# A softmax-weighted sum over a graph: pairs of groups on two engines, five groups of eight turned by TensorE, and three 256-column matmuls a tile

**Profiler page.** How to read it: one execution, slowest core, us unless ns; L and a number is a source line. 1 busy time by engine, 2 the same in 40 slices (tenths; PEclk the granted TensorE clock), 3 DMA queues, 4 the chain that set the end, 5 groups by cost and what they waited for, 6 DMA issues and landing times. The chain is left out here.

```text
span 3352.2 us, 51323 instructions
## 1 busy us (share of the span) xinstructions
PE 3063.2 (91%) x16644; PEld 2234.7 (67%) x16644; DVE 2453.7 (73%) x4415; ACT 2128.7 (64%) x2225; POOL 1804.2 (54%) x1078
## 2 busy tenths in 40 slices
PE   0798989899989898989899799999999999999998
PEld 0565555555555555555555588888888888888887
DVE  7999999899989998989998574455555445454444
ACT  5888888888888888888888454334344444444343
POOL 4999999999999999999998000000000000000000
PEclk9999999999999999999999899999999999999999
DMA  6899999999999999999998665555555555555553
GB/s 240 210 246 232 244 233 242 230 245 232 236 232 242 231 244 223 245 230 244 236 247 196 221 244 194 197 210 195 198 201 199 195 196 200 195 194 190 200 201 120
DMA packets 667782, 730.07 MB, mean 218 GB/s; under 512 B 551856, under 2 KB 601456, under 8 KB 601456
## 3 DMA queue, kind: packets, MB, share of 16 engines
q1 hardware_dynamic: 667504, 726.54, 75.2%
HBM read 575.28 MB, written 16.94 MB: 177 GB/s over the span
## 5 line engine op out<-in xcount | busy, mean ns | idle before, releaser
L570 PE MATMUL acc<-x_parts,wT_hi 128*128 128x512 f16 x4096 | 1378.2, 386 | 168.9 <-DMA wT_lo<-logits 148.8
L304 POOL TENSOR_TENSOR logits<-logits,scores 128x1024 f32<-128x1024 f32 x512 | 1215.5, 2399 | 95.8 <-ACT logits L339 72.8
L856 DVE TENSOR_TENSOR edges_lo<-edges,edges_hi 128x1024 fp32r<-128x1024 f32 x512 | 627.9, 1226 | 689.8 <-ACT edges_hi L779 688.8
L573 PE MATMUL acc<-x_parts,wT_lo 128*128 128x256 f16 x4096 | 1131.1, 276 | 0.6 <-issue 0.6
L779 ACT ACTIVATE edges_hi<-edges 128x1024 fp32r<-128x1024 f32 x512 | 543.0, 1061 | 853.9 <-PE a_acc L962 825.2
L570 PEld LDWEIGHTS acc<-x_parts,wT_hi 128*128 128x128 f16 x4096 | 405.7, 99 | 668.3 <-DMA wT_lo<-logits 174.8
L956 PE MATMUL a_acc<-edges_hi,support 128*128 128x512 f32 x2048 | 800.9, 391 | 20.4 <-DVE support L848 20.4
L959 PE MATMUL a_acc<-edges_lo,support 128*128 128x512 f32 x2048 | 797.7, 390 | 0.0
L962 PE MATMUL a_acc<-edges_hi,support 128*128 128x512 f32 x2048 | 797.6, 389 | 0.0
L748 POOL MEMSET passed<- 128x1 f16 x240 | 24.9, 104 | 1288.9 <-DMA edges<-in_adj_turned 1288.9
L439 DVE TENSOR_SCALAR absent<-logits 128x1024 f32<-128x1024 f32 x512 | 626.7, 1224 | 49.2 <-issue 31.4
(11 more groups left out here) (77 smaller groups left out, 1354.9 us busy)
## 6 DMA issues: line engine op xcount, KB each, us to landing
logits<-in_adj SPq DMA_DIRECT2D x256, 1024.0 KB, 5.3
edges<-in_adj_turned SPq DMA_DIRECT2D x256, 1024.0 KB, 4.6
y_rows<-y SPq DMA_DIRECT2D x64, 130.0 KB, 5.0
y_in<-y_rows SPq DMA_DIRECT2D x16, 520.0 KB, 3.9
x_again<-y_rows SPq DMA_DIRECT2D x16, 520.0 KB, 5.5
logits<-in_x SPq DMA_DIRECT2D x4, 2048.0 KB, 17.4
y<-in_x SPq DMA_DIRECT2D x64, 128.0 KB, 5.0
out<-y SPq DMA_DIRECT2D x16, 512.0 KB, 3.0
```

The source lines that it names most:

```text
L304: pool.tensor_tensor(chunk(o + 1, k), chunk(o, k), scores[:, k * GROUP:(k + 1) * GROUP], ALU.mult).then_inc(scaled, 1)
L570: pe.matmul(acc[off % 2][:, :], wT_hi[:, k % RING, tile], x_parts[:, j, :, :].rearrange("p a d -> p (a d)"), start=(j == 0), stop=(j == NB ...
L573: mm = pe.matmul(acc[off % 2][:, D:2 * D], wT_lo[:, k % RING, tile], x_parts[:, j, 0, :], start=False, stop=(j == NB - 1), skip_group_chec ...
L856: dve.tensor_tensor(low[:, k % RING, :], edges[:, k // 2 % PLACES, k % 2 * GROUP:(k % 2 + 1) * GROUP], high[:, k % RING, :].bitcast(F32), ...
```

**Old kernel.**

- time, median of 3 runs: 3352.33 us (3350.54 to 3353.3)
- profiled execution: 3353.98 us, span 3352.2 us
- PE busy: 3063.2 us (91%)
- DVE busy: 2453.7 us (73%)
- ACT busy: 2128.7 us (64%)
- POOL busy: 1804.2 us (54%)
- DMA: 730.07 MB

**Reference program.**

```python
# attention layer
scores  = x @ H_v                              # 8192
logits  = where(adj != 0, adj * scores[None, :], lowest)
e       = where(adj != 0, exp(logits - rowmax(logits)), 0)
weights = e / rowsum(e)
x = layernorm(x + weights @ x)
# convolution layer
A = adj + eye;  d = rowsum(A) ** -0.5
x = layernorm(x + relu((d[:, None] * A * d[None, :]) @ (x @ W.T)))
```

**Modification.** Group 7 of each block is now turned by PE too, so PE turns five groups (`BY_PE`) and DMA three (`BY_DMA`). The turned parts stand in two separate rings, three places for PE's and two for DMA's, in place of one ring of four. POOL's scaling and DVE's marking and masking treat two groups (2048 columns) in one instruction. The marker takes twice the PSUM, so `turned` has one buffer in place of two. Several distances ahead move by one step. PE computes high by high, high by low and low by high as three matmuls of 256 columns that add into the same 256 columns, and DVE adds one product to the residual in place of two.

```diff
-    LOAD_AHEAD, SUM_AHEAD, SCALE_AHEAD, MASK_AHEAD = 20, 17, 16, 15
-    EXP_AHEAD, HIGH_AHEAD, LOW_AHEAD, DMA_AHEAD, PE_AHEAD, PSUM_LOW_AHEAD = 6, 5, 4, 3, 3, 2
-    HIGHS = 3
+    LOAD_AHEAD, SUM_AHEAD, SCALE_AHEAD, MASK_AHEAD = 21, 18, 17, 15
+    EXP_AHEAD, HIGH_AHEAD, LOW_AHEAD, DMA_AHEAD, PE_AHEAD, PSUM_LOW_AHEAD = 6, 6, 5, 4, 3, 3
+    BY_PE, BY_DMA = [0, 2, 4, 6, 7], [1, 3, 5]
+    PE_PLACES, DMA_PLACES = 3, 2
...
-        high = sb("high", [P, HIGHS, GROUP], F16)
-        wT_hi = sb("wT_hi", [P, RING, GROUP], F16)
-        wT_lo = sb("wT_lo", [P, RING, GROUP], F16)
+        high = sb("high", [P, len(BY_DMA), GROUP], F16)
+        dma_hi = sb("dma_hi", [P, DMA_PLACES, GROUP], F16)
+        dma_lo = sb("dma_lo", [P, DMA_PLACES, GROUP], F16)
+        pe_hi = sb("pe_hi", [P, PE_PLACES, GROUP], F16)
+        pe_lo = sb("pe_lo", [P, PE_PLACES, GROUP], F16)
...
-        turned = [ctx.enter_context(nc.psum_tensor(f"turned{i}", [P, GROUP], F32)) for i in range(2)]
+        turned = ctx.enter_context(nc.psum_tensor("turned", [P, GROUP], F32))
         acc = [ctx.enter_context(nc.psum_tensor(f"acc{i}", [P, 2 * D], F32)) for i in range(2)]
-        absent = ctx.enter_context(nc.psum_tensor("absent", [P, GROUP], F32))
+        absent = ctx.enter_context(nc.psum_tensor("absent", [P, 2 * GROUP], F32))
...
+        def dma_place(off, k):
+
+            return dma_piece(0, off, k) % DMA_PLACES
+
+        def pe_place(off, k):
+
+            return pe_piece(0, off, k) % PE_PLACES
+
+        def await_place(eng, r, off, k, kinds, places):
+
+            i = kinds.index(k) - places
+            back, i = divmod(i, len(kinds))
+            if not static_below(r, number(r, off) + back, 0):
+                eng.wait_ge(multiplied, STEPS * number(r, off + back) + kinds[i] + 1)
+                return True
...
             def turn(r, off, k):
-                sp.wait_ge(low_ready, PAIRS * number(r, off) + k // 2 + 1)
+                sp.wait_ge(low_ready, dma_piece(r, off, k) + 1)
                 sp.sem_inc(carried, 1)
-                g = STEPS * number(r, off) + k
-                if not static_below(r, g, RING):
-                    sp.wait_ge(multiplied, g - RING + 1)
+                if await_place(sp, r, off, k, BY_DMA, DMA_PLACES):
                     sp.sem_inc(carried, 1)
-                for to, of in ((wT_hi, high_place(off, k)), (wT_lo, low_place(off, k))):
-                    sp.dma_start_transpose(to[:, k % RING, :].rearrange("p (t i) -> p t i", i=P), of
-                                           ).then_inc(dma_turned[k % RING], 16)
+                u = dma_place(off, k)
+                for to, of in ((dma_hi, high_place(off, k)), (dma_lo, low_place(off, k))):
+                    sp.dma_start_transpose(to[:, u, :].rearrange("p (t i) -> p t i", i=P), of
+                                           ).then_inc(dma_turned[u], 16)
...
+            def scale(r, off, t, o, k):
+                if t is not None and o == 0:
                     pool.wait_ge(scores_in[k // 2], 16)
-                if t is not None and t < 0:
+                if t is not None and o < 2:
                     pool.wait_ge(x_low, 2 * o + k // PAIRS + 1)
-                elif k % 2 == 0:
-                    pool.wait_ge(pe_turned, PAIRS * number(r, off) + k // 2 + 1)
                 else:
-                    await_dma_turned(pool, r, off, k)
+                    last = max(i for i in BY_PE if i <= k + 1)
+                    pool.wait_ge(pe_turned, pe_piece(r, o - 2, last) + 1)
+                    if k + 1 in BY_DMA:
+                        await_dma_turned(pool, r, o - 2, k + 1)
                 pool.wait_ge(adj_summed, PAIRS * number(r, o) + k // 2 + 1)
-                pool.tensor_tensor(chunk(o + 1, k), chunk(o, k), scores[:, k * GROUP:(k + 1) * GROUP],
-                                   ALU.mult).then_inc(scaled, 1)
+                pool.tensor_tensor(chunk(o + 1, k, 2), chunk(o, k, 2),
+                                   scores[:, k * GROUP:(k + 2) * GROUP], ALU.mult).then_inc(scaled, 1)
...
-                g = STEPS * number(r, off) + k
-                if k % 2 == 0:
-                    dve.wait_ge(adj_summed, PAIRS * number(r, off) + k // 2 + 1)
-                if not static_below(r, g, 1):
-                    dve.wait_ge(masked, g)
-                dve.tensor_scalar(absent[:, :], chunk(off, k), 0.0, MASKED, ALU.is_equal, ALU.mult
+                m = PAIRS * number(r, off) + k // 2
+                dve.wait_ge(adj_summed, m + 1)
+                if not static_below(r, m, 1):
+                    dve.wait_ge(masked, m)
+                dve.tensor_scalar(absent[:, :], chunk(off, k, 2), 0.0, MASKED, ALU.is_equal, ALU.mult
                                   ).then_inc(marked, 1)
 
             def mask(r, off, k):
-                u, g = off % SLOTS, STEPS * number(r, off) + k
-                dve.wait_ge(marked, g + 1)
-                dve.wait_ge(scaled, g + 1)
-                dve.memset(carrier[:, k:k + 1], 0.0)
-                dve.tensor_tensor_reduce(chunk(off, k), chunk(off + 1, k), absent[:, :], 1.0, 2 * MASKED,
-                                         ALU.add, ALU.max,
-                                         step_max[:, u, k:k + 1]).then_inc(masked, 1)
+                u, m = off % SLOTS, PAIRS * number(r, off) + k // 2
+                dve.wait_ge(marked, m + 1)
+                dve.wait_ge(scaled, m + 1)
+                dve.memset(carrier[:, k // 2:k // 2 + 1], 0.0)
+                dve.tensor_tensor_reduce(chunk(off, k, 2), chunk(off + 1, k, 2), absent[:, :], 1.0,
+                                         2 * MASKED, ALU.add, ALU.max,
+                                         pair_max[:, u, k // 2:k // 2 + 1]).then_inc(masked, 1)
...
             def low_from_psum(r, off, k):
-                dve.wait_ge(hi_ready, PAIRS * number(r, off) + k // 2 + 1)
-                dve.tensor_tensor(wT_lo[:, k % RING, :], turned[k // 2 % 2][:, :],
-                                  wT_hi[:, k % RING, :], ALU.subtract).then_inc(lo_ready, 1)
+                dve.wait_ge(hi_ready, pe_piece(r, off, k) + 1)
+                u = pe_place(off, k)
+                dve.tensor_tensor(pe_lo[:, u, :], turned[:, :], pe_hi[:, u, :],
+                                  ALU.subtract).then_inc(lo_ready, 1)
...
                     dve.wait_ge(multiplied, STEPS * b + STEPS)
-                    dve.scalar_tensor_tensor(out=y[:, u, 0:D], in0=acc[off % 2][:, D:2 * D],
+                    dve.scalar_tensor_tensor(out=y[:, u, 0:D], in0=acc[off % 2][:, 0:D],
                                              scalar=factor[:, u:u + 1], in1=y[:, u, 0:D],
                                              op0=ALU.mult, op1=ALU.add).then_inc(tail, 1)
                 elif n == 4:
-                    dve.scalar_tensor_tensor(out=y[:, u, 0:D], in0=acc[off % 2][:, 0:D],
-                                             scalar=factor[:, u:u + 1], in1=y[:, u, 0:D],
-                                             op0=ALU.mult, op1=ALU.add).then_inc(tail, 1)
...
             def turn(r, off, k):
-                m = PAIRS * number(r, off) + k // 2
-                pe.wait_ge(exp_done, m + 1)
-                if not static_below(r, m, 2):
-                    pe.wait_ge(lo_ready, m - 1)
+                pe.wait_ge(exp_done, PAIRS * number(r, off) + k // 2 + 1)
+                if not static_below(r, pe_piece(r, off, k), 1):
+                    pe.wait_ge(lo_ready, pe_piece(r, off, k))
                 for i in range(TILES):
                     at = k * GROUP + i * P
-                    mm = pe.transpose(turned[k // 2 % 2][:, i * P:(i + 1) * P],
+                    mm = pe.transpose(turned[:, i * P:(i + 1) * P],
                                       logits[:, off % SLOTS, at:at + P], ident[:, :])
                 mm.then_inc(pe_turned, 1)
 
...
                     pe.wait_ge(slots_free, number(r, off) + 2)
                 for k in range(STEPS):
                     o, there, kk = ahead(off, t, k, PE_AHEAD)
-                    if there and kk % 2 == 0:
+                    if there and kk in BY_PE:
                         turn(r, o, kk)
                     if not does(t, 0):
                         continue
-                    if k % 2 == 0:
-                        pe.wait_ge(lo_ready, PAIRS * number(r, off) + k // 2 + 1)
+                    if k in BY_PE:
+                        pe.wait_ge(lo_ready, pe_piece(r, off, k) + 1)
+                        hi, lo = pe_hi[:, pe_place(off, k), :], pe_lo[:, pe_place(off, k), :]
                     else:
                         await_dma_turned(pe, r, off, k)
+                        hi, lo = dma_hi[:, dma_place(off, k), :], dma_lo[:, dma_place(off, k), :]
                     for i in range(TILES):
                         j = k * TILES + i
                         tile = slice(i * P, (i + 1) * P)
-                        pe.matmul(acc[off % 2][:, :], wT_hi[:, k % RING, tile],
```

(88 more changed lines are left out.)

10 lines of the change are left out of this document (4 added, 6 removed).

**Outcome.** Run time went up by 2.1%.

The changed kernel takes 3421.97 us (median of 4 runs, 3419.11 to 3427.59), the kernel before beside it 3351.43 us: a ratio of 1.0214, 95% interval 1.0196 to 1.0231. It is 70.5 us slower where 84 us less were forecast. The convolution layer is as it was: from 2100 to 3300 us PE is busy for all of the 1200 us in both traces. The attention layer ends later.

A forecast was written before the change was run, and what follows sets the result against it. GpSimd was taken to bound the attention layer before, at 27.6 us a block; afterwards TensorE at 26.1 plus 0.5 us of waits, 26.6. Saving 1.35 us over about 62 blocks, 84 us, gave 3268 us, range 3215 to 3340.

The forecast's parts named there:

- GpSimd bounds the kernel before, and the change makes it cease to be the busiest: Attention layer: GpSimd's scalings and subtractions take 27.6 us a block before; losing a subtraction and widening scalings leaves about 25.1.
- Direct memory access loses two of eight transposes: Attention layer: one turned group moves from DMA to TensorE, taking two of eight DMA transposes a block; DMA's share was 0.96.
- VectorE falls from 25.8 to about 25 us: Attention layer, per block: VectorE gains one subtraction, joins eight marks and eight masks into four each, drops one tail operation (estimate).
- The third matmul is free, its weight load hides: TensorE's products: three matmuls of 256 columns take the same 0.33 us; the added weight load hides behind a matmul.
- TensorE becomes the limit at 26.1 us a block: Attention layer: TensorE needs 25.2 us a block before and gains eight transposes, at most 1.04 us, so it limits at about 26.1.
- 0.5 us of waits for the single buffer and for the transposes' shorter slack, so 26.6 us a block: Attention layer: 0.5 us added for near-equal engines, one `turned` buffer instead of two, and GpSimd needing DMA's turned data sooner.
- The strongest way to the other side: TensorE: unhidden second high-weight load at 0.05 us a tile adds 3.2 us a block, 29.3, about 3435 us; slower overall: 0.12.
- milder form: Milder way to a slower kernel: TensorE held at its single `turned` buffer by late copies of ScalarE and VectorE; no size given.

**Why the prediction was wrong.**

**The main cause: two loops through several engines, each about as long as the measured block, set the pace in place of the busiest engine.** One goes through the single buffer for the groups that TensorE turns. ScalarE had to stand still, 3.9 us a block, until VectorE had emptied the buffer and TensorE had filled it again, and VectorE then had 18.4 us of other work before it came to that buffer again. The other goes through SyncE, which waited about 5 us a block for the store of y to land before it issued the transposes that GpSimd's scaling waited for (4.5 us a block). The changed kernel took 3422.0 us. Taking SyncE's wait away alone gave 6 us (3416.0 us, and the intervals overlap), letting ScalarE copy the turned group one instruction earlier gave 14 us (3408.3), and both together 67 us (3355.2). A second buffer, with VectorE's narrow instructions of before, gave 49 us against the same kernel with one buffer (3466.6 to 3417.9), and with SyncE's wait gone another 91: 3326.9 us, 0.6% faster than the kernel before. That is 95 of the 154 us between the result and the forecast of 3268 us; the other 59 us are not accounted for by a run of their own, but in that kernel VectorE was busy for 962 of 1000 us, nearly all the time.

Step by step:

- *GpSimd bounds the kernel before, and the change makes it cease to be the busiest.* Right. It was busy 966 of 1000 us before and 843 after: 24.3 us a block, where 25.1 had been forecast.
- *Direct memory access loses two of eight transposes.* Right; the share of time that the DMA engines were busy went from 0.96 to 0.78.
- *VectorE falls from 25.8 to about 25 us.* Missed by 0.6 us: 885 us busy over 34.63 blocks are 25.6. VectorE's work lies in the first loop, so it counts there: with the narrow instructions put back and one buffer kept, VectorE worked 0.8 us more a block and the kernel took 3466.6 us, 45 more.
- *The third matmul is free, its weight load hides.* Right. Three matmuls of 256 columns take 0.33 us a tile, as one of 512 and one of 256 did; with the two matmuls put back the kernel took 3413.4 us, 9 us less, with intervals that overlap. The Trainium skill's "TensorE: Matmul & The Clock Gate", section "Back-to-back issue gap", gives N / 2.4 + 2.5 ns at full clock as the gap of an isolated matmul, 109.2 ns for 256 columns, and says that in a stream with weight loads it over-counts for large N (about 131 ns for 512 columns). The streams measured here, each matmul with its own weight load, kept to the formula and not to the 131 ns: 0.33 us for three of 256 columns, and 0.22 us for one of 512 in the kernel before.
- *TensorE becomes the limit at 26.1 us a block.* Near as its need: 1000 us less its 84.3 us of waits, over 34.63 blocks, are 26.4. But it wasn't the limit. Its granted clock was 0.97 here and 0.99 in the two kernels in which both loops were shortened, where its need by the same count was 25.9: so part of the excess went with the waits.
- *0.5 us of waits for the single buffer and for the transposes' shorter slack, so 26.6 us a block.* **This is the step that failed.** Both were named and priced together as a small add-on to a busy time. The measured block is 28.87 us, 2.3 us more, and over 62 blocks that is 141 us of the 154 us between forecast and result. What the runs showed in its place is two loops, each of which adds up to about a block. The first is 9.7 us from VectorE's emptying of the buffer over TensorE's turn and five instructions of ScalarE back to VectorE + 18.4 of VectorE's own queue = 28.1 us, with 0.2 of waiting in one block and 1.2 in the next. The second is 13.3 of GpSimd + 4.4 of SyncE's issues + 5.2 of the store + 4.7 of the transposes = 27.6 in one block, 29.2 in the block before.
- *The strongest way to the other side is an unhidden weight load, 3435 us.* Its time is 13 us off by luck, as its mechanism is false: the load is hidden. The "milder form", TensorE held at its single buffer by late copies, was one half of the real one, and not milder; the wait for the store, the other half, the prediction didn't name.

What stays open: how much of the changed kernel's time each of its parts costs by itself. The ring for the groups that DMA turns, which has two places, was not widened in any run, and with SyncE's wait for the store gone SyncE waited 72 of 1000 us for a place in it. Nor was SyncE's wait taken out of the kernel before; there GpSimd stood idle for only 34 of 1000 us. And the granted clock rose when both loops were shortened, so that some of the 67 us may be the clock's; no run tells the two apart. The turn of group 7 was not given back to the DMA alone, and the wide marks take the PSUM that a second buffer would need, so that pair was not tried.

**What to carry to other kernels.**

When a change brings all engines of a pipeline to within a few per cent of one another, the busiest engine is only a lower bound. Add up every ring that closes in one period from the durations of its instructions, and not from one engine's busy and idle time, which adds up to the block in any case: a buffer with its fill and its two emptyings together with whatever stands between them in each in-order queue; a queue that waits for its own store to land and then issues what others need. Where two such rings are of the same length, opening one shows almost nothing (6 and 14 us here) and opening both shows it all (67 us), so a null result for one edit does not clear its cause. A wait that cost little before, like SyncE's for the store (178 us in 1000, while GpSimd was busy for 966), has to be looked at again when the work behind it in its queue is given less slack.

**What the runs showed of the hardware.**

A transpose of 128 x 1024 by DMA held SyncE's queue for 1.23 to 2.60 us to issue (600 to 1600 us of the changed kernel; the medians of its two kinds are 1.24 and 1.33), a plain load 0.34 us. So each pair of transposes delayed the load behind it by about 2.6 us or more. The store of y landed 5.0 us after it was issued (median).

After a wait of 2.35 us TensorE's matmuls of 256 columns went at full pace from 998.75 us on, and then for some 3 us at half of it: three took 0.64 us and not 0.33, from 999.44 us on in the changed kernel. The granted clock had fallen to its lower level, 1.2 GHz:

```profile
999.30:1002.50 3.20, 3.20 (x18) 2.23 (x16) 1.65 (x6) 2.69 (x4) 3.20 (x2) 0.51 0.81 291
```

Between 600 and 1600 us of the changed kernel the clock fell so 17 times, for 3.4 us each, and each time within 1.4 us of TensorE's going on after a wait of 2.0 to 3.7 us; not every wait of that length had such a fall behind it. In the two kernels with both loops shortened it fell 5 and 7 times. So a wait for the buffer can cost more than itself.
